# Assignment of tokens and the experts' MLPs in one stage instead of two, with the work of both in one TensorE order

## What was changed

`stage_route` now does the work of both stages; `stage_experts` is empty, and the barrier of a stage without semaphores is left out. The stage has these parts:

- Scores by chunks of 512 rows: VectorE normalises each tile once, into XN; TensorE turns a chunk, multiplies with the centroids as the stationary operand (512 columns moving), ScalarE copies the 8 rows of scores out, TensorE turns them back. SP stores XN to `sorted`, in token order.
- The rounds are the same searches, but after each `rank_taken` makes a list of the chosen tokens at once: from the rank of each chosen token VectorE makes two one-hot arrays (`hot`, 17 wide, and `hot_col`, 32 wide), GpSimd multiplies the first by the tile number and by the row (`hot_tile`, `hot_own`), 64 small matmuls sum them up to the list, VectorE copies it out, SP writes it to HBM and reads it back as an index of four columns, and GpSimd gathers the rows from `sorted` with four indirect DMAs.
- `ExpertPlan` writes TensorE's order for asks and experts. Expert e begins at ask 12(e+1)+7.5 and is spread over the twelve asks that follow: `turn`, eight `up`, eight half `down`, seventeen units. What follows ask 84, the last, has no ask between it: the rest of expert 5, and experts 6 and 7.
- VectorE adds b2 (`add_bias`, in place of a matmul) between asking and waiting for the answer; GpSimd scatters each result to `hidden`, in token order, with indirect DMAs.
- At the end SP loads `hidden` in eight plain DMAs, VectorE combines as before, and the last normalisation is shared between VectorE (16 tiles) and ScalarE (16 tiles).

```diff
     def end_stage(self):
+        if not self.stage_sems:
+            return
...
+ASKS = 2 * (len(STEPS) + 1) + 2
+ROWS, COLS = CAP // 32 + 1, 32
+class ExpertPlan:
+    def __init__(self):
+        acts = []
+        for e in range(E):
+            told = ASKS * (e + 1) if e < E - 1 else ASKS * (E - 1) + 1
+            begin, unit = ASKS * (e + 1) + 7.5, ASKS / 17
+            acts += [(told + 2.5, "ids", e), (told + 2.6, "copy", e), (begin, "turn", e)]
+            acts += [(begin + unit * (1 + f), "up", e, f) for f in range(NF)]
+            for j in range(TPC):
+                acts += [(begin + unit * (9 + 2 * j + h), "down", e, j, h) for h in range(2)]
+                acts.append((begin + unit * (10 + 2 * j) + 0.05, "out", e, j))
+        acts += [(g, "ask", g) for g in range(ASKS * (E - 1) + 1)]
+        self.order = [a[1:] for a in sorted(acts, key=lambda a: a[0])]
...
             @block.sync
+                for e in range(E):
+                    if e >= 2:
+                        weights(e)
+                    sp.wait_ge(ids_out, e + 1)
+                    sp.dma_start(listed[e].rearrange("(a b) -> a b", b=COLS), ids[:, e % 2, :])\
+                        .then_inc(list_st[e % 2], 16)
+                    sp.wait_ge(list_st[e % 2], 16 * (e // 2 + 1))
+                    sp.dma_start(idx[:, e, :],
+                                 listed[e, 1:1 + CAP].rearrange("(p c) -> p c", c=TPC))\
+                        .then_inc(list_in[e % 2], 16)
...
             @block.gpsimd
-                for t in range(NT):
...
-                    pool.indirect_dma_start(
-                        k.sorted, bass.IndirectOffsetOnAxis(ap=k.slots[:, t:t + 1], axis=0),
-                        XN[:, t, :], None).then_inc(scattered, 16)
+                for e in range(E):
+                    if e == E - 1:
+                        one_hots(e)
+                        gather(e - 1)
+                    elif e:
+                        gather(e - 1)
+                    if e >= 3:
+                        scatter(e - 3)
+                    if e < E - 1:
+                        one_hots(e)
+                gather(E - 1)
+                for e in range(E - 3, E):
+                    scatter(e)
...
             @block.vector
+                def ask(ins):
+                    ins.then_inc(asked, 1)
+                    asks[0] += 1
+                    meanwhile(plan.between[asks[0] - 1])
+                    dve.wait_ge(told, asks[0])
...
             @block.tensor
+                for what, *x in plan.order:
+                    if what == "ask":
+                        tell(*x)
+                    elif what == "ids":
+                        e, = x
+                        pe.wait_ge(ranked, 2 * e + 2)
+                        pe.wait_ge(hot_done, 2 * e + 2)
...
+                        for t in range(NT):
+                            for part in (hot_own, hot_tile):
+                                mm = pe.matmul(PS[0:ROWS, 3, 256:256 + COLS], part[:, t, :],
+                                               hot_col[:, t, :],
...
+                    elif what == "turn":
+                        e, = x
+                        pe.wait_ge(gathered[e % 2], 16 * TPC * (e // 2 + 1))
+                        turn(hn[:, e % 2, :, :], 4)
+                    elif what == "up":
...
+def stage_experts(k):
+    pass
```

More of the change, by code:

```diff
@@ new lines, in add_bias, with meanwhile @@
+                def add_bias(e, j):
+                    dve.wait_ge(down, TPC * e + j + 1)
+                    if e >= 2:
+                        dve.wait_ge(scattered[e % 2], 16 * TPC * (e // 2))
+                    dve.tensor_tensor(io[:, e % 2, j, :], PS[:, 6 + j % 2, 0:D], b2[:, e, :],
+                                      ALU.add).then_inc(x_out, 1)
+                def meanwhile(acts):
+                    for what, *x in acts:
+                        if what == "copy":
+                            copy_ids(*x)
+                        elif what == "out":
+                            add_bias(*x)
@@ new lines, in _, with search @@
+                asks = [0]
+                def ask(ins):
[3 more added lines that the diff above has]
+                    dve.wait_ge(told, asks[0])
+                def search(keys):
+                    chain(dve.memset(found, 1.0))
+                    for i, step in enumerate(STEPS):
+                        chain(dve.scalar_tensor_tensor(
+                            out=reach[:, :, :],
+                            in0=keys.unsqueeze(1).broadcast_to([P, FAN, NT]), scalar=found,
+                            in1=grid[:, i, :].unsqueeze(2).broadcast_to([P, FAN, NT]),
+                            op0=ALU.subtract, op1=ALU.is_ge))
+                        with nc.allow_low_precision(reason="counts up to 32 are exact"):
+                            ask(dve.tensor_reduce(count[:, :], reach[:, :, :], AX.X, ALU.add))
+                        chain(dve.tensor_scalar(hit[:, :], PS[:, 2, 0:FAN], need, None,
+                                                ALU.is_ge))
+                        chain(dve.tensor_reduce(n_hit, hit[:, :], AX.X, ALU.add))
+                        chain(dve.scalar_tensor_tensor(
+                            out=found, in0=n_hit, scalar=float(step), in1=found,
+                            op0=ALU.mult, op1=ALU.add))
@@ L2093, in give_slots, with take_above, rank_taken @@
+                def take_above(keys):
+                    chain(dve.tensor_scalar(run[:, :], keys, found, None, ALU.is_gt))
+                    chain.post(dve.tensor_tensor(sel[:, :], sel[:, :], run[:, :], ALU.add))
+                    ask(dve.tensor_copy(pick[:, :], run[:, :]))
+                    chain(dve.tensor_reduce(total, PS[:, 2, 32:32 + NT], AX.X, ALU.add))
+                    chain(dve.tensor_tensor(need, need, total, ALU.subtract))
+                def rank_taken(e):
                     chain(dve.tensor_tensor_scan(run[:, :], ones[:, :], sel[:, :], 0.0, ALU.mult,
@@ L2094, in give_slots @@
                                                  ALU.add))
[L2095 to L2101, removed]
@@ L2143, in _ @@
+                    dve.wait_ge(ranked, 2 * e + 2)
+                for e in range(E - 1):
+                    chain.restart()
                     chain.post(dve.memset(need, float(CAP)))
@@ new lines, in _ @@
+                meanwhile(plan.after)
+                for t in range(NT):
+                    dve.wait_ge(h_in[t // TPC], 16)
+                    dve.scalar_tensor_tensor(out=X[:, t, :], in0=X[:, t, :], scalar=2.0,
+                                             in1=XN[:, t, :], op0=ALU.mult, op1=ALU.add)\
+                        .then_inc(combined, 1)
+                    if t:
+                        dve.wait_ge(combined, t)
+                        row_stats(dve, k, t - 1).then_inc(stat, 1)
```

403 lines of the change are left out of this document (274 added, 129 removed).

## The program it belongs to

```python
def balanced_assignment(scores):
    T, E = scores.shape
    C = T // E
    taken = jnp.zeros((T,), dtype=bool)
    parts = []
    for e in range(E):
        s = jnp.where(taken, -jnp.inf, scores[:, e])
        _, idx = jax.lax.top_k(s, C)
        parts.append(idx)
        taken = taken.at[idx].set(True)
    return jnp.concatenate(parts)
...
norm = layer_norm(feat, ln_g, ln_b)
scores = jax.lax.stop_gradient(norm @ centroids.T)
sort_by_expert = balanced_assignment(scores)
routed = feat[sort_by_expert].reshape(E, C, D)
h = layer_norm(routed, ln_g, ln_b)
h = jax.nn.gelu(jnp.einsum('ecd,edf->ecf', h, w1) + b1[:, None, :])
h = jnp.einsum('ecf,efd->ecd', h, w2) + b2[:, None, :]
out = routed + h
...
x = _layernorm(x + _L0_ffn_ref(x, ...), axis=-1)
```

## Where the time went without the edit

| | us |
|---|---|
| median of 3 runs | 4360.22 (4354.43 to 4363.12) |
| the profiled execution, its own time | 4360.39 |
| its span in the trace | 4358.7 |
| route and experts, from barrier to barrier | 636.6 of the span |

### Profiler output for the unedited kernel

One profiled execution on the slowest core, in us unless ns is written; L12 is line 12 of the kernel. 1 busy time (PEld: TensorE's weight loads), 2 busy tenths in 40 slices (PEclk: granted clock), 3 DMA queues, 4 the chain that ended last, 5 costly groups with the idle time before them and its releaser, 6 DMA issues. The chain is left out here.

```text
span 4358.7 us, 47735 instructions
## 1 busy us (share of the span) xinstructions
PE 3492.9 (80%) x16943; PEld 1763.7 (40%) x16943; DVE 2423.3 (56%) x4118; ACT 1683.0 (39%) x2694; POOL 1125.9 (26%) x967
## 2 busy tenths in 40 slices
PE   6889989876589999998997998412992688778799
PEld 2333444333233333333332655301661355456465
DVE  2999999999277676676771233672003133344212
ACT  4655555553135555455554121200220234333322
POOL 3766677765220012210000000002003422211000
PEclk9999999999799999999998999555996888889899
DMA  2222222221411211211201000002222655653100
GB/s 77 71 68 68 60 75 71 68 66 53 75 40 21 36 29 36 42 33 28 33 9 45 15 10 5 1 0 87 87 92 58 122 100 108 105 92 60 30 20 20
DMA packets 205940, 230.84 MB, mean 53 GB/s; under 512 B 57912, under 2 KB 155529, under 8 KB 204413
## 3 DMA queue, kind: packets, MB, share of 16 engines
q1 hardware_dynamic: 201502, 215.45, 21.6%
q0 software_dynamic: 4224, 12.59, 0.9%
HBM read 182.07 MB, written 45.88 MB: 52 GB/s over the span
## 5 line engine op out<-in xcount | busy, mean ns | idle before, releaser
L1363 DVE TENSOR_REDUCE g_mxp<-PS 128x1 f32<-128x512 f32 (+3 forms) x1280 | 723.0, 606 | 219.3 <-PE PS L1509 119.6
L1235 ACT ACTIVATE g_pT<-PS 128x1024 f32<-128x1024 f32 (+3 forms) x640 | 552.7, 894 | 476.2 <-PE PS L1524 282.4
L377 POOL TENSOR_TENSOR WB<-m_dtx,WB 128x1024 f32<-128x1024 f32 x256 | 601.6, 2354 | 297.0 <-DVE WB L521 269.7
L409 ACT ACTIVATE PS<-m_dt,m_A 128x512 f32<-128x512 f32 x512 | 353.3, 691 | 437.0 <-DVE WB L512 436.5
L1501 PE MATMUL PS<-g_KT,WB 96*128 96x512 bf16 (+3 forms) x1280 | 425.8, 360 | 105.9 <-DVE g_mxp L1363 93.0
L606 PE MATMUL PS<-WB,ident 128*128 128x512 f32 x1024 | 503.7, 615 | 0.0
L512 DVE TENSOR_TENSOR_SCAN WB<-PS,m_state,WB 128x512 f32<-128x512 f32 x384 | 471.1, 1269 | 14.9 <-ACT PS L409 14.8
L1524 PE MATMUL PS<-WB,g_KT 99*128 99x512 bf16 (+3 forms) x1280 | 358.2, 352 | 1.2 <-ACT g_pT L1235 0.6
L521 DVE TENSOR_TENSOR WB<-WB,PS 128x1024 f32<-128x1024 f32 x256 | 307.8, 1202 | 9.9 <-PE PS L592 4.2
L1501 PEld LDWEIGHTS PS<-g_KT,WB 96*128 96x128 bf16 x1280 | 116.4, 98 | 479.3 <-DVE g_mxp L1363 399.8
L1543 PE MATMUL PS<-g_pT,WA 128*32 128x512 f32 (+3 forms) x2560 | 301.9, 544 | 0.6 <-ACT g_pT L1235 0.6
(11 more groups left out here) (294 smaller groups left out, 5380.0 us busy)
## 6 DMA issues: line engine op xcount, KB each, us to landing
WB<-b_rows SPq DMA_DIRECT2D x256, 256.0 KB, 3.1
WB<-in_L_ffn_w SPq DMA_DIRECT2D x18, 1024.0 KB, 8.6
WB<-g_dq SPq DMA_DIRECT2D x96, 128.0 KB, 4.0
WB<-w_dq SPq DMA_DIRECT2D x96, 128.0 KB, 7.4
w_KT<-w_dk SPq DMA_DIRECT2D x96, 128.0 KB, 7.9
g_rden<-g_dn SPq DMA_DIRECT2D x128, 64.0 KB, 2.0
w_dv<-WA SPq DMA_DIRECT2D x8, 1024.0 KB, 5.6
w_V<-w_dv SPq DMA_DIRECT2D x16, 512.0 KB, 11.4
```

The costliest lines, as they stand in the source:

```text
L377: pool.tensor_tensor(hh[:, g % RING, :, :], dtx[:, MB * h:MB * h + MB, :], Bs[:, g % BRING, :].unsqueeze(1) .broadcast_to([P, MB, CH]), AL ...
L409: act.activation(PS[:, 2 + b, :], dt[:, c % 2, m, :], ACT.Exp, scale=Aneg[:, n, m:m + 1]).then_inc(dA_ready, 1)
L1235: act.activation(pT[:, n % 2, 2 * pair:2 * pair + 2, 0:width], PS[:, 2 * pair:2 * pair + 2, at:at + width], ACT.Exp, scale=DH ** -0.5).the ...
L1363: dve.tensor_reduce(mxp[:, q % 6, i % QB, hh:hh + per, k0 // CH if causal else 0], PS[:, 4 + m % 2, :].rearrange("p (h n) -> p h n", h=per ...
```

## Measured

Faster: a run takes 4.1% less time than it did.

The kernel after takes 4176.32 us (median of 4 runs, 4170.56 to 4183.07), the kernel before 4358.5 (median of 4): a ratio of 0.9586, 95% interval 0.9568 to 0.9604. Forecast were 4186, and a range of 4150 to 4245. The two old stages took 636.6 us; the new one runs from 2722.4 to 3169.7, 447.3, where 462.0 were forecast. So the sum was 14.7 too long, and part of that did not show in the time: the two stages behind this one, whose code is unchanged, took 999.8 before (4358.7 less 3358.9) and 1006.6 in this execution. In the ten kernels of the experiments, which leave those stages alone, they took between 995.9 and 1009.2. That is scatter, not something the change gives back.

The account below looks back on a forecast made before the run. It took the kernel as a VectorE-bound search, then TensorE-bound MLPs, with data moved between while both stand still. Seven terms summed to 462.0 us against 636.6, saving 174.6: 4186 us, low end 4150, high end 4245.

Parts of the forecast that it names:

- A: Scores stage, from the barrier: wide products bring TensorE's upper clock, 45.6 us; 65 at the lower clock.
- B: First search round, alone: 31.1 us, including 1.2 for GpSimd's products beside VectorE's, bounded between 0 and 2.4.
- C: Second round up to its eighth ask: 20.4 us, with the list 2 us late for the first `turn`.
- D: Five rounds with an expert in each: 43.5 us a round at the upper clock, 223.0 in all.
- E: Asks 80 to 84: 10.4 us for four gaps and 4.8 for the last round's end, 15.2.
- F: Work with no ask left, the rest of expert 5 and experts 6 and 7 at 31.7 each: 86.8 us.
- G: Tail, from `add_bias` and scatter through loads and normalising to the barrier: 39.9 us.
- a gap costs the larger, plus 0.3: Gaps between answers in expert rounds: the larger of VectorE's share and TensorE's units, plus 0.3; twelve sum to 41.1 us.
- Near 1.00 from the first expert to the last: Sign to look for: TensorE's granted clock through all experts; under 0.9 in the rounds would show the prediction wrong.
- the rival on a wavering clock: Expert rounds: clock wavers as asks and units alternate; at 0.80, 40 us over five rounds, 4226 us; chance 15%.
- No overlap: Expert rounds: each unit starts only when VectorE is idle; 100 us more, 4286 us; chance 3%.
- Late lists: Before `turn`: three transfers each 3 us longer beside weights and scatters; `turn` waits 4 us in six experts, 4210; chance 12%.

Follow-up runs that it names:

- experiment 5: The changed kernel with scores made as before, by products eight columns wide without the 512-column products and the small turns behind them: 4177.68 us, ratio 0.9601.
- experiment 6: The changed kernel with GpSimd's two products per round done by VectorE instead: 4179.59 us, ratio 0.959.
- experiment 2: The changed kernel with three spare 512-column matmuls, read by nobody, behind the two up units in each round's last gap: 4159.16 us, ratio 0.9545.
- experiment 4: The changed kernel with every turn, up and down behind the last ask, so no expert runs during a search: 4288.44 us, ratio 0.9841.
- experiments 7, 8: 7: changed kernel with turn and all units two asks earlier, 4204.63 us. 8: the same with weights of the next expert but one held until turn, 4189.03 us.
- experiment 9: The changed kernel with expert units ordered by a table, four at the round's end, and the list first behind ask 1: 4143.67 us, ratio 0.9504.

## Looking back

### Why the prediction came out

Measured lengths of the terms: A 45.5 (forecast 45.6), B 29.6 (31.1), C 20.3 (20.4), D 209.8 (223.0), E 16.4 (15.2), F 86.9 (86.8), G 38.8 (39.9). D runs from the first `turn` to that of expert 5 (2817.8 to 3027.6).

*A* was right: with the new form of the products the upper clock comes, and without it, it does not (experiment 5); that is worth 10.4 us of the stage. Whether it is their width or their fewer weight loads is not parted.

*B.* What GpSimd's products cost VectorE, bounded between 0 and 2.4, is 1.26 (taken: 1.2), and experiment 6 shows that they are the cause. It falls into the round behind, so B itself was 29.6 and C's first gap paid. The Trainium skill's rule ("SBUF — State Buffer", "SBUF: two separate sides") agrees with the rows in kind: the side that comes second waits for the other, GpSimd first (2.02 beside `r_hot_col`, 1.09 for its second product, where it came first). The upper end of 2.4 was not reached: VectorE came 1.27 into the 2.02 of the first product and 0.25 into the 1.09 of the second, and lost 0.62 and 0.64.

*C* was right: `turn` waited once, for expert 0, 0.9 us where 2 were forecast.

*D* is the term that was mis-sized, by 13.2 us. A round took 41.3 in each of the last three, not 43.5, and the first two 43.2 and 42.7. The step that failed is "a gap costs the larger, plus 0.3": the 0.3 for an answer's way exists only where VectorE sets the gap. Where TensorE does, its next unit starts 0.03 behind the ask, and the answer travels beside it; two halves cost 3.56, not 4.0. The kernel of experiment 2 has no dip of the clock in its rounds of 40.2, and there the six gaps that TensorE sets come to 20.8, where the list of twelve has 22.85. The other six agree with the list, with B's 1.2 added, to 0.1, and nothing of the 1.2 for uncovered weight loads is seen beyond that. So a round was put 3.3 too long, which makes 16.7 in five, and the 5.5 for a late and slow start were 3.0. Against that stands a loss the forecast did not have, 6.0 from the clock: 1.2 in each of the last three rounds and 2.5 in the second.

*The clock.* "Near 1.00 from the first expert to the last" was wrong: in D it is 0.94. The mechanism of the rival on a wavering clock was there, at the one place the forecast named for it, the pause at the round's end, which is 2.96 and not 2; the price was 7.4 us (experiment 2), not 40. That short idling lets the clock go down and up is what the Trainium skill says ("TensorE: Matmul & The Clock Gate", "A second HAM failure mode: psum-queue depth-cycling"); here the clock was down for 3.4 us behind each of the last three pauses of 2.96, for 6.8 around the second and not at all behind the first, and filling the pause ended it.

*The other rivals.* No overlap: experiment 4 shows that kernel at 4288, 2 from the 4286 worked out for it, and the change 112 away from it. Late lists: not so here, but the margin is thin. The 16 us that should remain were 14.2 (from the last matmul of a list, 2930.74, to `turn`, 2944.95), against a chain of about 11 that was sized rightly. Two asks earlier, 7.5 remain, and `turn` stands 7.3: nearly half of it because the weights start into the gathers, the rest because the chain is longer than the time left (experiments 7, 8). The rival's own words, "3 us longer beside weights", were the right mechanism for the first half.

### What to carry to other kernels

Where two engines answer each other in turn, list the gaps with the share of each engine, charge the larger one alone, and put the work of one into the gaps where the other is long; equal spacing by count cost 29 us of the stage here (447.3 against 418.2 with the table of experiment 9, which also puts the list earlier). Look for the pauses as much as for the work: a pause of 3 us was paid twice, the second time through the clock, and useless matmuls in it made the kernel faster. Before a step is moved earlier, see which transfer its last instruction releases, and what that will run beside.

### What the runs showed of the hardware

- With TensorE busy 10.0 of 10 us, the granted clock was 0.50 where products of eight columns stood between the turns and 1.00 where products of 512 did (experiment 5): busy time alone did not raise it.
- TensorE stood idle for 2.96 us at the end of five rounds of the changed kernel: behind the first of these pauses the clock stayed at 1.00, around the second it was 0.50 for 6.8 us, and behind the other three for 3.4 us. After a pause of 1.57 behind two halves of `down` it stayed at 1.00; after one of 1.24 behind single units with pauses between them it fell in three rounds of five (experiment 9).
- A product of 128x544 bf16 took GpSimd 1.09 us where it came before VectorE's, and VectorE 0.72; run on GpSimd beside VectorE a pair cost VectorE 1.26.
- Gathers of 128 rows landed 1.8 us behind the end of the last issue without the weights beside them, and 6.5 us with 2 MB of weights starting at that moment (experiments 7, 8).
